# Layer-3 experts: token rows gathered per tile from a slot table, outputs scattered per choice and mixed in a last stage

## The diff under test

L3f has one set of 72 tiles (SLOT_TILES) for all 32 blocks, as L1f has. In `prepare` SP stores the normalized rows in token order, while they are made. DVE works out lane and tile of each slot, and for each of the 64 pairs (choice, block) two small matrices: `marked` (128 x 128, a one at the token's lane) and `tokened` (128 x 72, the token's number at its tile). PE adds up the 64 products of them into one PSUM tile of 128 x 72, which holds for each slot the number of its token and choice plus one, and zero for an empty slot. From it DVE makes two integer tables: `source`, the token, and `target`, the row choice x 4096 + token of the output, or a row past the end for an empty slot.

In the tile stage (`compute_slot_tiles`) POOL gathers the rows of each tile by `source` and scatters its outputs by `target` to `rows_out`, where rows past the end are skipped; the outputs have four buffers. SP has nothing to do there, and no tokens are mixed there. In the last stage (`mix`) SP loads both outputs of four blocks at a time with plain DMAs, four turns ahead, DVE adds them with their shares, and ACT's queue stores the result. `combine`, the scatters and gathers of the halves and 11 of the 30 zero stores of L1x go. The scan over the blocks has one doubling step more, since there is one run of 32 blocks where there were two of 16.

```diff
-        ZEROS = (SLOT_TILES + TILES_AHEAD) // ZERO_TILES, (HALF_TILES + TILES_AHEAD) // ZERO_TILES
+        ZEROS = (SLOT_TILES + TILES_AHEAD) // ZERO_TILES
...
-            compute_half_tiles(nc, sh, phase, w, c, expert, kept, slot, share, rows_in, rows_out, NF)
-            combine(nc, sh, phase, slot, share, rows_out[1])
+            compute_slot_tiles(nc, sh, phase, w, c, expert, tile, NF)
+            mix(nc, sh, phase, share)
...
+            marked = sh.stores[1 - SIDE[phase]][:, 0:PAIRS * P].rearrange("p (j q) -> p j q", j=PAIRS)
+            tokened = sh.scratch(phase, 0, (PAIRS, TILES))
+            tokens2 = core.sb("tokens_second", [P, BATCH])
+            found = core.ps("INV", [P, BANK])[:, 0:TILES]
...
-                sh.load_params(sp, next_phase)
+                for t in range(TURNS):
+                    rows = slice(t * G, (t + 1) * G)
+                    sp.wait_ge(xn_ready, t + 1)
+                    sp.dma_start(rows_in[t * G * P:(t + 1) * G * P, :].rearrange("(b p) d -> p b d", p=P),
+                                 kept[:, rows, :]).then_inc(kept_stored, 16)
+                sp.wait_ge(kept_stored, TURNS * 16)
...
-            pool.wait_ge(placed, 1)
-            for b in range(HALF):
-                for k in range(2):
-                    pool.indirect_dma_start(out=rows_in[0], out_offset=bass.IndirectOffsetOnAxis(ap=slot[:, k, b:b + 1], axis=0),
-                                            in_=kept[:, b, :], in_offset=None).then_inc(scattered, 16)
-            pool.wait_ge(scattered, 2 * HALF * 16)
...
+                def find(j):
+                    if j % CHUNK == 0:
+                        pe.wait_ge(marked_ready, j // CHUNK + 1)
+                    pe.matmul(found, marked[:, j, :], tokened[:, j, :], start=(j == 0), stop=(j == PAIRS - 1)).then_inc(found_ready, 1)
+                for j in range(PAIRS):
+                    find(j)
...
+                for k, at in enumerate((best, second)):
+                    last = dve.tensor_scalar(tile_of[:, k, :], at[:, :], -(P / 2 + 0.5), 1.0 / P, ALU.add, ALU.mult)
+                link(last)
+                link(dve.tensor_scalar(tile_of[:, :, :], tile_of[:, :, :], ROUND, None, ALU.add))
+                link(dve.tensor_scalar(tile_of[:, :, :], tile_of[:, :, :], -ROUND, None, ALU.add))
+                for k, at in enumerate((best, second)):
+                    last = dve.scalar_tensor_tensor(out=lane_of[:, k, :], in0=tile_of[:, k, :], scalar=-float(P), in1=at[:, :],
+                                                    op0=ALU.mult, op1=ALU.add)
+                link(last)
+                link(dve.tensor_scalar(lane_of[:, :, :], lane_of[:, :, :], -1.0, None, ALU.add))
+                link(dve.tensor_scalar(tokens2[:, :], c["tokens"][:, 0:BATCH], float(BATCH * P), None, ALU.add))
+                lanes = lane_of[:, :, :].rearrange("p k b -> p (k b)")
+                for first in range(0, PAIRS, CHUNK):
+                    many = slice(first, first + CHUNK)
+                    dve.tensor_tensor(marked[:, many, :], c["tiles"].unsqueeze(1).broadcast_to([P, CHUNK, P]),
+                                      lanes[:, many].unsqueeze(2).broadcast_to([P, CHUNK, P]), ALU.is_equal)
+                    for j in range(first, first + CHUNK):
+                        last = dve.tensor_scalar(tokened[:, j, :], c["tiles"][:, 0:TILES], pair(tile_of, j),
+                                                 (tokens2 if j >= BATCH else c["tokens"])[:, j % BATCH:j % BATCH + 1], ALU.is_equal, ALU.mult)
+                    last.then_inc(marked_ready, 1)
+                shares()
+                owners()
+                dve.wait_ge(found_ready, PAIRS)
+                link(dve.tensor_scalar(over[:, 0:TILES, 0], found, float(BATCH * P) + 0.5, -float(BATCH * P), ALU.is_ge, ALU.mult))
+                link(dve.scalar_tensor_tensor(out=over[:, 0:TILES, 1], in0=found, scalar=-1.0, in1=over[:, 0:TILES, 0], op0=ALU.add, op1=ALU.add))
+                dve.tensor_scalar(tile.source[:, :], over[:, 0:TILES, 1], 0.0, None, ALU.max)
+                link(dve.tensor_scalar(spare[:, :], found, 0.0, float(3 * BATCH * P), ALU.is_equal, ALU.mult))
+                dve.scalar_tensor_tensor(out=tile.target[:, :], in0=found, scalar=-1.0, in1=spare[:, :], op0=ALU.add, op1=ALU.add)
...
-        y = core.sb("outputs", [P, 2, D])
+        y = core.sb("outputs", [P, QUAD, D])
...
+            def gather(t):
+                if t >= QUAD:
+                    pool.wait_ge(turned, t - QUAD + 1)
+                pool.indirect_dma_start(out=rows[:, t % QUAD, :], out_offset=None, in_=sh.dram["rows_in"],
+                                        in_offset=bass.IndirectOffsetOnAxis(ap=tile.source[:, t:t + 1], axis=0)).then_inc(loaded[t % QUAD], 16)
+            def add(t):
+                pool.wait_ge(y_ready, t + 1 + CREDIT)
+                pool.indirect_dma_start(out=out, out_offset=bass.IndirectOffsetOnAxis(ap=tile.target[:, t:t + 1], axis=0),
+                                        in_=y[:, t % QUAD, :], in_offset=None,
+                                        bounds_check=2 * BATCH * P - 1, oob_is_err=False).then_inc(added[t % QUAD], 16)
+            for t in range(QUAD):
+                gather(t)
+            for t in range(TILES):
+                if t + QUAD < TILES:
+                    gather(t + QUAD)
+                add(t)
+            for k in range(QUAD):
+                pool.wait_ge(added[k], 16 * (TILES // QUAD))
...
-                dve.wait_ge(stored[b.slot], b.round * 16)
+                if not isinstance(b.n, int) or b.n >= QUAD:
+                    dve.wait_ge(added[b.k % QUAD], b.i * 16)
                 detach_wait(dve)
-                dve.tensor_copy(y[:, b.slot, :], Y[:, b.slot, 0:D]).then_inc(y_ready, 1)
+                dve.tensor_copy(y[:, b.k % QUAD, :], Y[:, b.slot, 0:D]).then_inc(y_ready, 1)
...
+def mix(nc, sh, phase, share):
+    G, AHEAD = 4, 4
+    TURNS = BATCH // G
+        core = Core(nc, ctx, phase + "mix")
+        both = core.sb("chosen_rows", [P, AHEAD, 2, G, D])
+        acc = core.sb("mixed", [P, 2, G, D])
+        loaded = [core.sem(f"chosen{s}_loaded") for s in range(AHEAD)]
+        first_added, second_added = core.sem("first_added"), core.sem("second_added")
+                if t >= AHEAD:
+                    sp.wait_ge(second_added, t - AHEAD + 1)
+                for k in range(2):
+                    at = (k * BATCH + t * G) * P
+                    sp.dma_start(both[:, t % AHEAD, k, :, :],
+                                 sh.dram["rows_out"][at:at + G * P, :].rearrange("(b p) d -> p b d", p=P)).then_inc(loaded[t % AHEAD], 16)
+        @block.scalar
+        def _(act):
+            for t in range(TURNS):
+                act.wait_ge(second_added, t + 1)
+                act.dma_start(sh.dram["out"][t * G:(t + 1) * G].rearrange("b s d -> s b d"), sh.x[:, t * G:(t + 1) * G, :]).then_inc(stored, 16)
+            act.wait_ge(stored, TURNS * 16)
+            for t in range(TURNS):
+                dve.wait_ge(loaded[t % AHEAD], (t // AHEAD + 1) * 32)
+                for j in range(G):
+                    b = t * G + j
+                    last = dve.scalar_tensor_tensor(out=acc[:, t % 2, j, :], in0=both[:, t % AHEAD, 0, j, :], scalar=share[:, 0, b:b + 1],
+                                                    in1=sh.x[:, b, :], op0=ALU.mult, op1=ALU.add)
+                last.then_inc(first_added, 1)
+                dve.wait_ge(first_added, t + 1)
+                for j in range(G):
+                    b = t * G + j
+                    last = dve.scalar_tensor_tensor(out=sh.x[:, b, :], in0=both[:, t % AHEAD, 1, j, :], scalar=share[:, 1, b:b + 1],
+                                                    in1=acc[:, t % 2, j, :], op0=ALU.mult, op1=ALU.add)
+                last.then_inc(second_added, 1)
```

More of the change, by code:

```diff
@@ L30 @@
 TILES_AHEAD = 4
-HALF_TILES = BATCH + 8
 def detach_wait(eng):
@@ L2189, in hidden @@
                 act.activation(silu[:, b.slot, :, :], H[:, b.slot, 0:2, :], ACT.Silu).then_inc(silu_ready, 1)
-            hidden(Turn(0, 0))
-            with act.Fori(0, TILES // QUAD) as i:
-                for s in range(QUAD):
-                    hidden(Turn(i, s + 1, QUAD))
+            turns(act, hidden)
         @block.tensor
@@ L2225, in _ @@
             turn_rows(Turn(0, 1))
-            with pe.Fori(0, TILES // QUAD) as i:
-                for s in range(QUAD):
-                    b = Turn(i, s, QUAD)
-                    first_product(b.plus(1))
-                    turn_rows(b.plus(2))
-                    second_product(b)
+            turns(pe, turn)
         @block.vector
@@ L2303, in combine @@
[L2303 to L2314 removed]
+                if holds(b, 2):
+                    fetch(b.plus(2))
+                    empty_rows(b.plus(2))
```

274 lines of the change are left out of this document (95 added, 179 removed).

## The computation

```python
t = x.reshape(-1, D)
probs = jax.nn.softmax(t @ Wg.T + bg, axis=-1)
topw, topi = jax.lax.top_k(probs, 2)
topw = topw / jnp.sum(topw, axis=-1, keepdims=True)
combine = jnp.sum(jax.nn.one_hot(topi, 8, dtype=t.dtype) * topw[..., None], axis=1)
def body(acc, packed):
    w1e, w2e, ce = packed
    gate, up = jnp.split(t @ w1e.T, 2, axis=-1)
    return (acc + ce[:, None] * ((jax.nn.silu(gate) * up) @ w2e.T), None)
```

## Where the time went without the edit

| | us |
|---|---|
| timed runs, median of 3 | 3510.93 |
| timed runs, lowest and highest | 3508.59, 3511.24 |
| span of the profiled execution | 3632.7 |
| L3f in it: end of `prepare`, PE idle | 3229.7 to 3278.5 |
| L3f in it: tile stage | 3278.5 to 3581.6 |
| L3f in it: `combine` | 3581.6 to 3632.7 |

### Profiler output for the unedited kernel

One profiled execution on the slowest core, in us unless ns is written; L12 is line 12 of the kernel. 1 busy time (PEld: TensorE's weight loads), 2 busy tenths in 40 slices (PEclk: granted clock), 3 DMA queues, 4 the chain that ended last, 5 costly groups with the idle time before them and its releaser, 6 DMA issues. The chain is left out here.

```text
span 3632.7 us, 74176 instructions
## 1 busy us (share of the span) xinstructions
PE 3010.8 (83%) x24093; PEld 2134.9 (59%) x24102; DVE 2320.2 (64%) x5140; ACT 1697.5 (47%) x2908; POOL 1319.8 (36%) x1326
## 2 busy tenths in 40 slices
PE   6996899999979998399978999995564899835983
PEld 5885232232238887289966777773343677624883
DVE  6887566666335664014438888877997899832564
ACT  4774788888834442033323444442444566510110
POOL 1111455556514440520003333320435677533023
PEclk9998999999989997599989999997787899967997
DMA  2001444444333203332231111110000433112334
GB/s 102 16 14 34 118 133 121 124 125 130 99 142 117 100 18 126 126 138 72 70 123 51 56 51 53 50 40 16 1 0 19 175 117 117 65 41 94 98 103 133
DMA packets 196205, 302.07 MB, mean 83 GB/s; under 512 B 24560, under 2 KB 133232, under 8 KB 189808
## 3 DMA queue, kind: packets, MB, share of 16 engines
q1 hardware_dynamic: 183648, 266.40, 23.4%
q0 software_dynamic: 12432, 34.10, 2.9%
HBM read 216.51 MB, written 75.50 MB: 80 GB/s over the span
## 5 line engine op out<-in xcount | busy, mean ns | idle before, releaser
L2518 ACT ACTIVATE params<-L0f_Z,params 128x1024 f32<-128x1024 f32 x512 | 532.6, 1113 | 83.9 <-PE L0f_Z L2574 83.7
L2495 POOL TENSOR_TENSOR L0f_mixed<-L0f_mixed,L0f_gated 128x512 f32<-128x512 f32 x240 | 332.1, 1384 | 291.6 <-DVE L0f_gated L2738 291.3
L2574 PE MATMUL L0f_Z<-params,L0f_w_stacked 128*128 128x512 f16 x1024 | 296.9, 388 | 34.1 <-ACT params L2518 23.2
L2738 DVE SCALAR_TENSOR_TENSOR L0f_gated<-L0f_O,params 128x512 f32<-128x512 f32 x240 | 180.0, 750 | 224.0 <-PE L0f_O L2583 147.9
L2583 PE MATMUL L0f_O<-params 128*32 128x512 f32 x2048 | 275.1, 609 | 0.4 <-ACT params L2518 0.4
L860 POOL TENSOR_TENSOR params<-params,L2x_recip_den 128x512 f32<-128x512 f32 x128 | 134.8, 1053 | 353.8 <-DVE L2x_recip_den L1115 353.3
L2574 PEld LDWEIGHTS L0f_Z<-params,L0f_w_stacked 128*128 128x128 f16 x1024 | 70.6, 98 | 289.6 <-ACT params L2518 265.9
L2209 PE MATMUL L3ftiles_H<-L3ftiles_rowsT,L3ftiles_w_tile 128*128 128x128 f32 x1296 | 166.9, 284 | 51.0 <-DVE L3ftiles_rowsT L2237 36.0
L2209 PEld LDWEIGHTS L3ftiles_H<-L3ftiles_rowsT,L3ftiles_w_tile 128*128 128x128 f32 x1296 | 161.8, 199 | 63.1 <-DVE L3ftiles_rowsT L2237 41.1
L2880 POOL TENSOR_SCALAR L2f_hidden_int<-params 128x1024 bf16<-128x1024 f32 x32 | 119.2, 3724 | 200.1 <-ACT params L2907 198.2
L1848 PE MATMUL L1fprepare_K<-L1fprepare_ctxT,params 128*128 128x256 f32 x512 | 130.1, 414 | 59.4 <-issue 51.4
(11 more groups left out here) (508 smaller groups left out, 7698.5 us busy)
## 6 DMA issues: line engine op xcount, KB each, us to landing
params<-gates_dram SPq DMA_DIRECT2D x512, 128.0 KB, 3.2
params<-side_dram SPq DMA_DIRECT2D x32, 1024.0 KB, 4.8
keysT_dram<-L1fprepare_keysT SPq DMA_DIRECT2D x32, 512.0 KB
params<-keysT_dram SPq DMA_DIRECT2D x32, 512.0 KB
rows_in_dram<-L1x_zero SPq DMA_DIRECT2D x30, 512.0 KB, 3.3
L3ftiles_rows<-rows_in_dram SPq DMA_DIRECT2D x84, 128.0 KB
rows_out_dram<-L3ftiles_outputs SPq DMA_DIRECT2D x80, 128.0 KB
L1ftiles_rows<-rows_in_dram SPq DMA_DIRECT2D x76, 128.0 KB
```

Of the source, the lines that this page charges most:

```text
L2495: pool.tensor_tensor(acc[:, b.slot, m % KT, :], acc[:, b.slot, m % KT, :], tmp[:, m % 2, :], ALU.add).then_inc(mixed, 1)
L2518: act.activation(hid[:, n % 4, :, :], Z[:, n % 2, :, :], ACT.Gelu, bias=w["b1"][:, n // 4:n // 4 + 1]).then_inc(hid_ready, 1)
L2574: mm = pe.matmul(Z[:, n % 2, s, :], w1s[:, e, :], stack[:, b.slot, t, 2 * half + s, :], start=True, stop=True)
L2738: dve.scalar_tensor_tensor(out=out, in0=O[:, m % 2, :], scalar=w["b2"][:, e:e + 1], in1=gb[:, e % AHEAD, m % KT, :], op0=ALU.add, op1=ALU. ...
```

## A guess before measuring

Taken as bounds: POOL's scatters in prepare, TensorE in the tiles, POOL's gathers in the last stage. 16.5 + 23.0 - 1.7 + 6 + 3.5 = 47.3 off 3510.9 gave 3463.6 us; case range 3452 to 3480, overall 3450 to 3535.

## Timing with the edit

| | before | changed |
|---|---|---|
| timed runs, median (lowest to highest), us | 3511.09 (3508.59 to 3512.16), 4 runs | 3458.95 (3457.37 to 3460.95), 4 runs |
| span of the profiled execution, us | 3632.7 | 3456.3 |

The account below looks back on a forecast made before the run.

Parts of the forecast that it names:

- The sign and the size: Whole kernel: 47.3 us faster, with a chance of 0.77 for faster.
- The case that was forecast: Whole kernel: hand-offs mostly not late in timed runs, 3463.6 us, chance 0.57.
- the three rivals: Late hand-offs in timed runs, 3544, chance 0.24; POOL bounding a tile, 3489, 0.14; last stage at 164 GB/s, 3501, 0.05.
- the late hand-offs: Beside POOL's indirect DMAs in layers 1 and 3: products taken up late, 117.4 us, mostly in the profiled execution, not timed ones.
- Eight tiles fewer: Layer-3 tile stage: 80 tiles become 72 at 2.87 us each, gaining 23.0 us if TensorE stays the bound.
- Mixing out: Tile stage: taking the mixing of tokens out gains 6 us, bounds 0 and 8.
- Prepare: Before the tile stage: VectorE's table work of 32.2 us replaces 48.7 us with POOL's scatters, gaining 16.5 us.
- The last stage: End of the kernel: plain loads and stores replace POOL's gathers, 47.5 us in place of 51.1, gaining 3.5 us.
- The last scatter before the mix: Between tile stage and mix: the last scatter adds 0.7 us, part of a -1.7 us term.
- POOL beside the tiles: Tile stage: two indirect DMAs per tile take 2.53 to 2.64 us, under TensorE's 2.87, so nothing on the path.

Follow-up runs that it names:

- e6: The changed kernel with 80 layer-3 tiles in place of 72, the eight added ones empty; 3487.28 us.
- e1: The kernel before with the 32 mixing operations of the tile stage left out, POOL's gathers kept; 3502.89 us.
- e2: The kernel before with the 32 mixing operations and POOL's 32 gathers of the tile stage left out; 3500.43 us.
- e7: The changed kernel with SP's plain loads and stores in place of POOL's gathers and scatters in the tile stage; 3450.10 us.
- e0: The kernel before, profiled again without any edit; 3509.87 us, span 3508.0.
- e10: The changed kernel with weight copies on ScalarE and the mix in the block of the tiles, SP waiting for the scatters alone; 3455.24 us.
- e11: The changed kernel with weight copies on ScalarE, the mix in the tiles' block, and unused matmuls on TensorE before and between the table's chunks; 3451.82 us.

## Review

### Why the prediction was right, and where it was off

- **The sign and the size**: right, 52.1 us against 47.3. The case that was forecast is the one that came; the three rivals did not. The bounds given for the terms add up to 3456.6 and 3481.1, not to the 3453 and 3480 that stand there.
- **Whose the late hand-offs are**: that they are not in the timed runs was right, and it decided the sign. That they come with profiled execution as such, and would grow with more indirect DMAs to a span some 200 us above the median, was wrong: the changed kernel's span is 2.7 us below its median, and a second profile of the kernel before has none. They were one execution's.
- **Eight tiles fewer, 23.0 us**: right; e6 gives 23.7 for eight added ones.
- **Mixing out, 6 us, bounds 0 and 8**: too small; e1 and e2 give 8.8 and 2.5, from their traces 10.4 together (237.2 to 226.8). The 8.0 left over in the first profile had been cut from a disturbed stage. POOL gives 2.85 back (e7), and the unrolled last turns, which make no further tile's product, gain 1.7 (the last two steps are 2.65 and 1.40 us in place of 2.87). With 23.0 for the tiles and a start that is 0.6 later, 23.0 + 10.4 + 1.7 - 2.85 - 0.6 is the 31.8 of the table within 0.2.
- **Prepare, 16.5 us**: too good by 3.5. Scalings take 0.228 us from start to start, not 0.17: 64 x 0.058 = 3.7 more; I had chosen inside bounds whose upper end, 0.20, was too low. All chunks ran at 1.2 GHz, which stood there as the bound, and cost 3.0 us. Leaving the block takes 1.5, not 4.6: 2.66 of the 5.0 of the earlier trace rows were POOL's DRAIN behind its scatters, which went with them, and I had kept it.
- **The last stage, 3.5 us, bounds 0 and 5**: the part from the first load to the end was mis-sized, 47.5 in place of 39.8. In its middle 382 GB/s were moved, where I had taken 327 as the most:

```profile
3426.00:3446.00 20.00, 0.00 (x0) 0.00 (x0) 16.82 (x42) 0.00 (x0) 0.00 (x0) 0.50 1.09 382
```

- **The last scatter before the mix, 0.7 us**: it costs 4.2 (7.1 us from the last copy to the first load, in e0 2.9). The scatter's issue and landing make some 1.0 of that, near the 0.7; the other 3.16 are POOL's DRAIN, which the sum does not have. e10 gets 4.1 back.
- **POOL beside the tiles, nothing**: right for the pace, and closer than I had it: 2.81 of 2.87. It was not nothing, but 2.85 us (e7), of which one step has 1.6.

The terms that were too good and too bad nearly cancel: by the table the three stretches are off by -3.5, +3.8 and +4.4 us. That the total is off by 4.8 only is in part luck.

### What to carry to other kernels

Where a profiled span stands far above the timed median, profile the same kernel again before any term is taken from it; a second look decided here what one sum could only suggest. Two indirect DMAs per tile on POOL, 2.81 us with their gaps beside TensorE's 2.87, cost 2.85 us over the 72 tiles, so they were cheap there, but not free. Moving VectorE's copy to ScalarE shortened the scatters and left the time as it was; whether it helps where POOL is the bound was not run. What the indirect DMAs cost at the end of their block was more, 3.16 us of POOL's DRAIN that all engines waited for: look whether the next stage can wait for the landings alone, as in e10. In this kernel TensorE began the table at half its clock after a rest, and unused matmuls that filled the rests let the first gather come 3.0 us earlier (e11).
